# Gated graph steps: each weight product finishes one half before the other, and the operands of the matmuls get new places in SBUF

## The edit

In the four products u3, w4, w3 and w5 the loop over the halves j goes outside and the loop over the two input tiles d inside, so that half 0 is finished before half 1 begins. The tensors in SBUF are declared in another order: by their declared sizes, w5 now starts 640 bytes past a multiple of 2,048, w3 768 bytes, the second slot's node rows (nat 1) and r*h 512 bytes, and the second slot's state (hT 1) 960 bytes. The small tensors for biases and moments become views of two tensors of 128 bytes in each partition.

```diff
--- before.py
+++ after.py
@@ -117,26 +117,41 @@
         sb("to_row", [P, (-RESERVED % ROW) // 4])
         adjT_hi = sb("adjT_hi", [P, NT, N], F32R)
         adjT_lo = sb("adjT_lo", [P, NT, N], F32R)
-        wT_hi = {w: sb(f"{w}T_hi", [P, DT, D], F32R) for w in WEIGHTS}
-        wT_lo = {w: sb(f"{w}T_lo", [P, DT, D], F32R) for w in WEIGHTS}
-        nat_hi = pair_of("nat_hi", [P, NT * D], F32R)
-        nat_lo = pair_of("nat_lo", [P, NT * D], F32R)
-        hT_hi = pair_of("hT_hi", [P, DT, N], F32R)
-        hT_lo = pair_of("hT_lo", [P, DT, N], F32R)
+        wT_hi, wT_lo = {}, {}
+        for w in ("u3", "w4", "u5"):
+            wT_hi[w] = sb(f"{w}T_hi", [P, DT, D], F32R)
+            wT_lo[w] = sb(f"{w}T_lo", [P, DT, D], F32R)
+        nat_hi = [sb("nat_hi0", [P, NT * D], F32R)]
+        nat_lo = [sb("nat_lo0", [P, NT * D], F32R)]
+        hT_hi = [sb("hT_hi0", [P, DT, N], F32R)]
+        hT_lo = [sb("hT_lo0", [P, DT, N], F32R)]
         aT_hi = sb("aT_hi", [P, DT, N], F32R)
         aT_lo = sb("aT_lo", [P, DT, N], F32R)
+
+        ident = sb("ident", [P, P])
+        nat_hi.append(sb("nat_hi1", [P, NT * D], F32R))
+        nat_lo.append(sb("nat_lo1", [P, NT * D], F32R))
         rh_hi = sb("rh_hi", [P, DT, N], F32R)
         rh_lo = sb("rh_lo", [P, DT, N], F32R)
 
-        ident = sb("ident", [P, P])
-        bias_in = sb("bias_in", [P, len(BIASES), DT])
-        bias = sb("bias", [P, 3, DT])
-        minus_half = sb("minus_half", [P, NT])
-        minus_mean = sb("minus_mean", [P, NT])
-        moments = pair_of("moments", [P, NT, 2], F32)
-        var_eps = pair_of("var_eps", [P, NT], F32)
-        rstd = pair_of("rstd", [P, NT], F32)
-        stats = pair_of("stats", [P, NT, 6], F32)
+        small = sb("small", [P, 32])
+        bias_in = small[:, 0:10].rearrange("p (b t) -> p b t", t=DT)
+        bias = small[:, 10:16].rearrange("p (g t) -> p g t", t=DT)
+        minus_half = small[:, 16:20]
+        minus_mean = small[:, 20:24]
+        wT_hi["w5"] = sb("w5T_hi", [P, DT, D], F32R)
+        wT_lo["w5"] = sb("w5T_lo", [P, DT, D], F32R)
+
+        moment_space = sb("moment_space", [P, 32])
+        moments = [moment_space[:, 8 * s:8 * s + 8].rearrange("p (t m) -> p t m", m=2) for s in range(SLOTS)]
+        var_eps = [moment_space[:, 16 + 4 * s:20 + 4 * s] for s in range(SLOTS)]
+        rstd = [moment_space[:, 24 + 4 * s:28 + 4 * s] for s in range(SLOTS)]
+        wT_hi["w3"] = sb("w3T_hi", [P, DT, D], F32R)
+        wT_lo["w3"] = sb("w3T_lo", [P, DT, D], F32R)
+
+        stats = [sb(f"stats{s}", [P, NT, 6]) for s in range(SLOTS)]
+        hT_hi.append(sb("hT_hi1", [P, DT, N], F32R))
+        hT_lo.append(sb("hT_lo1", [P, DT, N], F32R))
 
         x_in = pair_of("x_in", [P, NT, D], F32)
         x_mixed = pair_of("x_mixed", [P, NT, D], F32)
@@ -422,16 +437,6 @@
                                    first and d == 0, last and d == DT - 1)
                 return done
 
-            def weigh_both(two_banks, w, m_hi, m_lo, done, last=True):
-
-                for d in range(DT):
-                    for j in range(HALVES):
-                        cols = slice(j * P, (j + 1) * P)
-                        mm = product(two_banks[j], wT_hi[w][:, d, cols], wT_lo[w][:, d, cols], m_hi[:, d, :],
-                                     m_lo[:, d, :], d == 0, last and d == DT - 1)
-                        if done is not None and d == DT - 1:
-                            mm.then_inc(done, 1)
-
             def adjacency(p, k, j, first=False):
 
                 s = k % SLOTS
@@ -493,20 +498,24 @@
 
 
                     pe.wait_ge(h_lo_ready, half(p, k, 1))
-                    weigh_both(u_bank, "u3", hT_hi[s], hT_lo[s], u_done)
+                    for j in range(HALVES):
+                        weigh(u_bank[j], "u3", j, hT_hi[s], hT_lo[s]).then_inc(u_done, 1)
 
                     pe.wait_ge(a_lo_ready, half(p, k, 1))
                     if k == 0:
                         pe.wait_ge(prep_lo, len(PREP))
-                    weigh_both(ra_bank, "w4", aT_hi, aT_lo, r_done)
+                    for j in range(HALVES):
+                        weigh(ra_bank[j], "w4", j, aT_hi, aT_lo).then_inc(r_done, 1)
 
                     if k > 0:
                         pe.wait_ge(z_ready, half(p, k - 1, 1))
-                    weigh_both(z_bank, "w3", aT_hi, aT_lo, z_done)
+                    for j in range(HALVES):
+                        weigh(z_bank[j], "w3", j, aT_hi, aT_lo).then_inc(z_done, 1)
 
                     if k > 0:
                         pe.wait_ge(v_ready, half(p, k - 1, 1))
-                    weigh_both(v_bank, "w5", aT_hi, aT_lo, None, last=False)
+                    for j in range(HALVES):
+                        weigh(v_bank[j], "w5", j, aT_hi, aT_lo, last=False)
                     pe.wait_ge(rh_lo_ready, half(p, k, 1))
                     for j in range(HALVES):
                         weigh(v_bank[j], "u5", j, rh_hi, rh_lo, first=False).then_inc(v_done, 1)
```

## The computation

```python
def _L0_gnn_ref(x, in_mat, out_mat, w3_w, w3_b, u3_w, u3_b, w4_w, w4_b, w5_w, w5_b, u5_w, u5_b):
    B, N, D, T = (64, 128, 256, 3)
    def _lin(v, W, b):
        return jnp.einsum('...i,oi->...o', v, W) + b
    h = x
    for _ in range(T):
        a_in = jnp.einsum('nm,bmd->bnd', in_mat, h)
        a_out = jnp.einsum('nm,bmd->bnd', out_mat, h)
        av = jnp.concatenate([a_in, a_out], axis=-1)
        z = jax.nn.sigmoid(_lin(av, w3_w, w3_b) + _lin(h, u3_w, u3_b))
        r = jax.nn.sigmoid(_lin(av, w4_w, w4_b) + _lin(h, u3_w, u3_b))
        hv = jnp.tanh(_lin(av, w5_w, w5_b) + _lin(r * h, u5_w, u5_b))
        h = (1.0 - z) * h + z * hv
    return h

x = _layernorm(x + _L0_gnn_ref(x, adj, adj, ...), axis=-1)
```

## Baseline

| | before |
|---|---|
| median of three runs | 942.77 us |
| the profiled execution's own time | 942.77 us |
| its span, first to last instruction | 941.0 us |
| mean granted TensorE clock | 0.994 |
| PE busy | 926.0 us (98%), 4,098 matmuls |
| DVE busy | 821.1 us (87%) |
| ACT busy | 475.6 us (51%) |
| POOL busy | 30.8 us (3%) |

### Profiler output for the unedited kernel

How to read it: one execution, slowest core, us unless ns; L and a number is a source line. 1 busy time by engine, 2 the same in 40 slices (tenths; PEclk the granted TensorE clock), 3 DMA queues, 4 the chain that set the end, 5 groups by cost and what they waited for, 6 DMA issues and landing times.

```text
span 941.0 us, 11675 instructions
## 1 busy us (share of the span) xinstructions
PE 926.0 (98%) x4098; PEld 767.0 (82%) x4098; DVE 821.1 (87%) x1366; ACT 475.6 (51%) x794; POOL 30.8 (3%) x37
## 2 busy tenths in 40 slices
PE   9999999999999999999999999999999999999994
PEld 8888888888888888888888888888888888888883
DVE  6888899888998889978898888988889888898877
ACT  5544555455544554455445554555445544554443
POOL 2000000000000000000000000000000000000005
PEclk9999999999999999999999999999999999999997
DMA  6321232223222321233113411243113321231111
GB/s 202 89 67 45 54 81 89 68 68 80 53 89 67 95 61 45 89 86 92 45 45 99 120 49 45 46 132 89 45 45 83 118 67 45 65 92 45 45 36 55
DMA packets 67360, 68.90 MB, mean 73 GB/s; under 512 B 5264, under 2 KB 62608, under 8 KB 67344
## 3 DMA queue, kind: packets, MB, share of 16 engines
q1 hardware_dynamic: 67184, 68.70, 26.4%
q0 software_dynamic: 160, 0.01, 0.0%
HBM read 19.40 MB, written 8.39 MB: 30 GB/s over the span
## 4 chain that ended last, share of the span: by engine, by line
PE 97%; POOL 1%; issue 1%; DVE 1%; ACT 0%; POOLq 0%; DVEq 0%
PE bank L413 32%; PE bank L414 32%; PE bank L415 32%; PE bank L459 1%; PE bank L465 0%; POOL hT L404 0%; POOL x_mixed L401 0%; DVE rh_lo L861 0%; POOL rstd L389 0%; DVE rh L857 0%; PE bank L472 0%; POOLq L101 0%; DVE y L833 0%; DVE bank L853 0%; ACT z_sb L613 0%
## 5 line engine op out<-in xcount | busy, mean ns | idle before, releaser
L553 ACT CAST aT_hi<-bank 128x512 fp32r<-128x512 f32 x96 | 56.6, 589 | 198.8 <-PE bank L415 198.8
L413 PE MATMUL bank<-adjT_hi,nat_hi 128*128 128x512 f32 x384 | 149.5, 389 | 0.0
L415 PE MATMUL bank<-adjT_hi,nat_lo 128*128 128x512 f32 x384 | 149.4, 389 | 0.0
L414 PE MATMUL bank<-adjT_lo,nat_hi 128*128 128x512 f32 x384 | 149.4, 389 | 0.0
L853 DVE TENSOR_TENSOR bank<-bank,u_sb 128x512 f32<-128x512 f32 x96 | 65.8, 699 | 81.0 <-PE bank L415 80.7
L581 ACT ACTIVATE v_sb<-bank,bias 128x512 f32<-128x512 f32 x96 | 66.2, 690 | 80.0 <-PE bank L415 80.0
L734 DVE STREAM_TRANSPOSE h_blocks<-hT 128x512 f32<-128x512 f32 x94 | 101.7, 1082 | 0.0
L601 ACT ACTIVATE r_sb<-bank,bias 128x512 f32<-128x512 f32 x96 | 65.3, 689 | 56.5 <-DVE bank L853 56.5
L588 ACT COPY u_sb<-bank 128x512 f32<-128x512 f32 x96 | 56.3, 587 | 71.9 <-PE bank L415 67.6
L415 PEld LDWEIGHTS bank<-adjT_hi,nat_lo 128*128 128x128 f32 x384 | 72.1, 188 | 15.0
L413 PEld LDWEIGHTS bank<-adjT_hi,nat_hi 128*128 128x128 f32 x384 | 72.1, 188 | 15.0
(11 more groups left out here) (99 smaller groups left out, 1920.4 us busy)
## 6 DMA issues: line engine op xcount, KB each, us to landing
nat<-h_blocks SPq DMA_DIRECT2D x188, 128.0 KB, 2.7
x_in<-in_x_dram SPq DMA_DIRECT2D x16, 512.0 KB, 4.2
x_res<-x_in SPq DMA_DIRECT2D x16, 512.0 KB, 3.9
x_mixed<-in_x_dram SPq DMA_DIRECT2D x15, 512.0 KB, 3.5
hT<-x_blocks SPq DMA_DIRECT2D x60, 128.0 KB, 2.8
out_dram<-y SPq DMA_DIRECT2D x15, 512.0 KB, 4.8
adj_in<-in_adj_dram SPq DMA_DIRECT2D x2, 512.0 KB, 4.8
change<-in_L_gnn_u_w_dram SPq DMA_DIRECT2D x2, 256.0 KB, 7.7
```

What stands on the lines that cost most here:

```text
L413: nc.tensor.matmul(bank[:, :], w_hi, m_hi, start=first, stop=False)
L414: nc.tensor.matmul(bank[:, :], w_hi, m_lo, start=False, stop=False)
L415: return nc.tensor.matmul(bank[:, :], w_lo, m_hi, start=False, stop=last)
L553: nc.scalar.copy(aT_hi[:, j, :], ra_bank[j][:, :]).then_inc(a_hi_ready, 1)
```

## Expected

The prediction took the tensor engine to bound the kernel, with about 914 us of the 941 us span in matmuls. It summed 942.8 us less 0.1 for the tail, nothing for the places, to 942.7 us, range 931 to 949.

## On the chip

Change in run time: +0.86%.

The changed kernel takes 950.82 us (median of four runs, 950.34 to 951.09) against 942.82 us (942.24 to 942.99) of the kernel before: a ratio of 1.0086, with a 95% interval of 1.0067 to 1.0103. That is 8.0 us slower, and 1.8 us above the upper end of the range. The profiled execution took 950.59 us, with a span of 948.8 us; the mean granted clock is 0.994, as before.

What follows compares the result with a forecast made beforehand.

Steps and rivals of the forecast that it cites:

- What bounds it: Whole loop: TensorE is busy 58.00 of 58.00 us; only matmul spacing, 226.7 ns, can move the time much.
- The order of the halves: u3, w4, w3, w5: first half complete 0.68 us sooner, second half unchanged; pays nothing in the loop.
- changing banks less often: TensorE's weight products: fewer bank changes buy nothing, as matmuls are 0.227 us apart with either pattern.
- The 0.1 us that I granted the tail: Last unit, where VectorE's sum leads the tail: the earlier first half saves 0.1 us at most.
- The places: SBUF starts moved off multiples of 2,048 bytes, touching 2,592 matmuls: no effect expected, as spacing is the same at many places.
- rival: Moved operands: a start off 2,048 bytes costs 3 ns in 2,592 matmuls, 7.8 us, giving 950.6 us; chance of slower 0.26.
- The gain that I allowed for: Moved operands: new places return a third of 13.3 ns in 2,592 matmuls, giving 931 us; chance of faster 0.26.

## Afterwards

### Why the prediction missed

**The main cause.** The changed kernel is slower (950.8 against 942.8 us) because two operands of the matmuls now start off a multiple of 256 bytes in SBUF: the w5 weights, at 640 bytes past a multiple of 2,048, and the second slot's state, which is streamed, at 960. With the new places and the old order of the halves the kernel took 950.68 us; with every operand padded to a multiple of 256, and all else of the change kept, it took 942.7 us. In a product with such an operand a matmul starts its successor later than the 226.7 ns of the others, by 6.3 ns on average for w5 and 6.7 for the state, and seven matmuls behind w5 and five behind u3 on the state are slow as well. By the starts in the trace, w5 costs 113 ns in each of 48 units (5.4 us), the state 100 ns in each of 24 (2.4 us).

**What bounds it.** That TensorE bounds the kernel, and only the spacing of the matmuls can move the time, was right: it is busy for 58.00 of 58.00 us in a window of the loop before and after, and the count in the window fell from 258 to 255 or 256.

**The order of the halves.** That it completes a first half 0.68 us sooner and gains nothing was right. With the new order and the old places the first sum began 4.28 us into the unit and not 4.96, the low part of r*h was ready 9.17 us into it in both, and the kernel took 942.78 us. That changing banks less often buys nothing was right too: the matmuls of that kernel are 226.7 ns apart. (The prediction had all weight products change banks every 3 matmuls; u5 kept one for 6 in the old kernel already, at the same pace.) The 0.1 us that I granted the tail is too little to be seen.

**The places: the step that failed.** The prediction said that the spacing is the same for tensors at many different places, and so expected no effect. That term of the sum was put at nothing, and it measured 7.8 us of the loop. The places in the trace of the old kernel were not many of the kind that counts. Each tensor that the matmuls of the loop read started at a multiple of 2,048 bytes, and the tiles of weights within them at multiples of 512, so every row I leaned on was a case of one residue: 0 past a multiple of 256. The change brought in 640 and 960, which are 128 and 192 past one. Rows of aligned operands can't show what a misaligned one costs. The prediction said so itself in its rival, and still ended its range at 949 us, below the 950.6 that this rival gave.

**The rival, and its sum.** The way to slower that I named was that a start off 2,048 bytes costs 3 ns in 2,592 matmuls, 7.8 us. Its time is nearly the measured one (8.0 us), but by luck: two of its terms are wrong and cancel. Starts at 512, 768, 1,024 and 1,280 bytes are free, so it takes a start off 256, not off 2,048. That leaves 48 x 12 of w5 and 24 x 12 of the state, 864 matmuls; and each costs (48 x 113 + 24 x 100) / 864 = 9.1 ns with its wake, three times what I put.

**The gain that I allowed for.** I left room for new places to give back part of the 13.3 ns that a matmul takes above its 512 columns. No placement did: the pace in every undisturbed product of all eight kernels is 226.7 ns. The Trainium skill, in "TensorE: Matmul & The Clock Gate", section "Wait — 56ns, not 53.3ns?", gives N / 2.4 GHz plus about 2.5 ns for back-to-back matmuls at the full clock, 215.7 ns for 512 columns; these fp32r matmuls, each with a weight load of its own, are 226.7 ns apart and do not agree with it, and the measurement decides.

**Legal is not fast.** The Trainium skill, in "SBUF — State Buffer", section "Operand start alignment", lets an fp32 operand start at any multiple of 4 bytes, and says that this is about legality and not speed. All starts here satisfy it, and the speed differs: 226.7 ns a matmul at multiples of 256; on average 6.0 to 6.7 ns more with weights at 640 or 1,088 bytes past a multiple of 2,048 or a streamed operand at 640 or 960; and 2.2 ns more with the streamed state at 1,344.

**What stays open.** Why well-placed matmuls behind a slow product are slow too, and what makes 256 bytes the step, is not shown. Only 64, 128 and 192 bytes past a multiple of 256 were tried, 192 under the streamed operand alone, and only with fp32r operands of these shapes. All starts are reckoned from the declared sizes and from the padding in front, and no trace shows the addresses themselves.

### What to carry to other kernels

Where TensorE is busy without a gap, compute the start of each matmul operand from the declared sizes in front of it, and keep those starts at multiples of 256 bytes, as far as fp32r matmuls of 512 columns like these go; a small tensor of biases or statistics declared ahead of an operand is enough to spoil it, and some bytes of padding mend it. To claim that a placement is harmless, look for rows that hold its residue, not for rows of many tensors. And completing half of a result sooner is worth nothing when what the bottleneck waits for needs the other half too.

### What the runs showed that I had not expected

- Both the weights and the streamed operand pay for a start off 256, and about alike: 75.8 ns for the 12 matmuls of w5 (weights at 640), 80.0 ns for the 12 of u3 (streamed at 960), 78.4 for w3 (weights at 1,088), 71.7 for u5 (r*h streamed at 640). The state at 1,344 costs less, 2.2 ns a matmul.
- The loss outlasts the product with the misplaced operand: 31.7 ns in u5 behind w5, 19.9 ns in w4 behind u3, though the operands of both are well placed.
- The streamed state costs 6.7 ns in each of its twelve matmuls in turn, while w5 goes from 1.7 to 14.2 ns from one matmul to the next, in the same pattern in every unit.
- Mending either tensor alone gives back its own share (5.4 us of the loop left after the state is mended, 2.4 us after w5 is), and the two make up the 7.8 us that both cost together.
